# Weight pieces of the attention heads loaded one block earlier, last value stores waited for later, batch 0 transposed first

## What was changed

Three things. (1) The last waits on the value stores move from the end of the context block to the end of the value block. (2) In the value block the transposes go through all four column chunks of batch 0 first, then batch 1; a value weight chunk is split beside each of the first four; and the first value product waits for five free banks' worth of work in place of all eight. (3) Four of the five first weight pieces of the heads block are loaded during the value block, once its own weights are split. The heads block uses the four places that `weights_in` has, with a table `PLACE`; query piece 1 keeps place 3 to itself, is loaded ahead of the output pieces and is split in slot -9 in place of -7.

```diff
--- before.py
+++ after.py
@@ -155,7 +155,7 @@
         s_rooted, s_norm = k.sem("rooted1"), k.sem("norm1_steps")
 
         s_k = [k.sem(f"keys_stored{i}") for i in range(2)]
-        s_v = [k.sem(f"values_stored{i}") for i in range(2)]
+        s_v = k.values_stored = [k.sem(f"values_stored{i}") for i in range(2)]
         NB = len(bank)
         LC = B * L // 512
         s_first = [k.sem(f"ctx_first_rows_in{i}") for i in range(KC)]
@@ -226,7 +226,6 @@
                                      kv[:, a, :, 1, :]).then_inc(s_wv, 16)
             for i in range(2):
                 sp.wait_ge(s_k[i], len(key_turns) // 2 * 2 * 16)
-                sp.wait_ge(s_v[i], LT // 2 * 16)
             sp.wait_ge(s_wv, 16 * KC)
 
         @block.gpsimd
@@ -361,6 +360,8 @@
         bk = k.sb("k_bias", [P, G], F32, c)
         s_c = k.sem("attn_consts_in")
 
+        first_in = {("w", a): k.sem(f"h_in_w{a}") for a in (0, 1, 2, 4)}
+
 
 
         with ExitStack() as c2:
@@ -393,9 +394,17 @@
                 with nc.allow_non_contiguous_dma(reason="bias columns"):
                     sp.dma_start(bq[:, :], io["bq"].rearrange("(h p) -> p h", p=P)).then_inc(s_c, 16)
                     sp.dma_start(bk[:, :], io["bkv"].rearrange("(g s p) -> p g s", g=G, s=2)[:, :, 0]).then_inc(s_c, 16)
+                sp.wait_ge(s_wl, KC)
+                kw = io["wkv"].rearrange("(k p) (g s d) -> g s p k d", p=P, g=G, s=2)[0, 0]
+                qw = io["wq"].rearrange("(k p) (g h d) -> g h p k d", p=P, g=G, h=QPG)[0]
+                for place, a, src in ((0, 0, kw), (3, 1, qw[0]), (2, 2, qw[1]), (1, 4, qw[3])):
+                    sp.dma_start(k.stage[:, place, :].rearrange("p (k d) -> p k d", k=KC), src)\
+                        .then_inc(first_in["w", a], 16)
                 sp.wait_ge(s["free"], len(WTURNS))
                 sp.dma_start(w8.rearrange("w p k e -> p w k e"), wT[:, :, :, :]).then_inc(s["out"], 16)
                 sp.wait_ge(s_c, 48)
+                for stored in k.values_stored:
+                    sp.wait_ge(stored, LT // 2 * 16)
                 sp.wait_ge(s["out"], 16)
 
             @block.tensor
@@ -411,7 +420,7 @@
                     last.then_inc(s["tr"], 1)
 
                 for i in range(n_tr):
-                    kc, b = divmod(i, B)
+                    b, kc = divmod(i, KC)
                     if i >= NB:
                         pe.wait_ge(s_free, i - NB + 1)
                     for j in range(TB):
@@ -421,7 +430,7 @@
                 pe.wait_ge(s_wl, KC)
                 for t in range(NT):
                     i = n_tr + t
-                    pe.wait_ge(s_free, n_tr if t == 0 else i - NB + 1)
+                    pe.wait_ge(s_free, i - NB + 1)
                     for q in range(KC):
                         last = three_pass(nc, bank[i % NB][:, :], YT[0][:, q, t * P:t * P + P],
                                           YT[1][:, q, t * P:t * P + P], WV[0][:, q, :], WV[1][:, q, :],
@@ -434,9 +443,9 @@
             @block.scalar
             def _(act):
                 for i in range(n_tr):
-                    kc, b = divmod(i, B)
-                    if i % 2:
-                        nc.scalar.activation(WV[0][:, i // 2, :], wv[:, i // 2, :], ACT.Copy).then_inc(s_wh, 1)
+                    b, kc = divmod(i, KC)
+                    if i < KC:
+                        nc.scalar.activation(WV[0][:, i, :], wv[:, i, :], ACT.Copy).then_inc(s_wh, 1)
                     act.wait_ge(s_pe, i + 1)
                     nc.scalar.activation(YT[0][:, kc, b * T:b * T + T], bank[i % NB][:, :],
                                          ACT.Copy).then_inc(s_hi, 1)
@@ -473,11 +482,10 @@
                     clip_out(nc, b16[i % 2][:, 0:512], wT[:, w, kc, :], -127.0, 127.0).then_inc(s["free"], 1)
 
                 for i in range(n_tr):
-                    kc, b = divmod(i, B)
-                    if i % 2:
-                        q = i // 2
-                        dve.wait_ge(s_wh, q + 1)
-                        nc.vector.tensor_tensor(WV[1][:, q, :], wv[:, q, :], f32(WV[0][:, q, :]),
+                    b, kc = divmod(i, KC)
+                    if i < KC:
+                        dve.wait_ge(s_wh, i + 1)
+                        nc.vector.tensor_tensor(WV[1][:, i, :], wv[:, i, :], f32(WV[0][:, i, :]),
                                                 ALU.subtract).then_inc(s_wl, 1)
                     dve.wait_ge(s_hi, i + 1)
                     sl = slice(b * T, b * T + T)
@@ -501,7 +509,7 @@
                         evacuate(2 * (t - W_AFTER) + 1)
 
 
-        heads_block(k, c, VF, YT, pos, bq, bk)
+        heads_block(k, c, VF, YT, pos, bq, bk, first_in)
 
 
 class Plan:
@@ -566,7 +574,7 @@
     return v if v > 0 else None
 
 
-def heads_block(k, c, VF, YT, pos, bq, bk):
+def heads_block(k, c, VF, YT, pos, bq, bk, FIRST_IN):
 
 
 
@@ -603,9 +611,11 @@
     s = {n: k.sem("h_" + n) for n in names.split()}
 
 
-    STAGED = [("w", 0), ("o", 0), ("o", 1), ("o", 2), ("o", 3), ("w", 1), ("w", 2), ("w", 3), ("w", 4)]
-    s_piece = {i: k.sem(f"h_in_{i[0]}{i[1]}") for i in STAGED}
-    assert len(STAGED) == PIECES + QPG and len(STAGED) % 3 == 0
+
+    STAGED = [("w", 0), ("w", 1), ("o", 0), ("o", 1), ("o", 2), ("o", 3), ("w", 2), ("w", 3), ("w", 4)]
+    PLACE = dict(zip(STAGED, (0, 3, 1, 2, 0, 1, 2, 0, 1)))
+    s_piece = {i: FIRST_IN[i] if i in FIRST_IN else k.sem(f"h_in_{i[0]}{i[1]}") for i in STAGED}
+    assert len(STAGED) == PIECES + QPG
     s_off = [sum((m + 1) * P for m in range(i)) for i in range(TB)]
 
 
@@ -619,7 +629,7 @@
     sequence = sorted(start, key=lambda i: start[i] % PER)
     assert len(sequence) % 2 == 0
 
-    SPLIT = {("w", 0): -10, ("o", 0): 22, ("o", 1): 23, ("o", 2): 24, ("o", 3): 25, ("w", 1): -7, ("w", 2): -4,
+    SPLIT = {("w", 0): -10, ("o", 0): 22, ("o", 1): 23, ("o", 2): 24, ("o", 3): 25, ("w", 1): -9, ("w", 2): -4,
              ("w", 3): -1, ("w", 4): 2}
     SPLIT_V = tuple(QPG * TB * b + 3 for b in range(B))
     OUT_HI = 13
@@ -636,8 +646,10 @@
             what, a = piece
             i = STAGED.index(piece)
             mine = (turn[0], turn[1] + (what == "w"))
-            for j in range(i - 3, i - len(STAGED), -3):
+            for j in range(i - 1, i - len(STAGED) - 1, -1):
                 before = STAGED[j]
+                if PLACE[before] != PLACE[piece]:
+                    continue
                 other = (turn[0], turn[1] - (j < 0) + (before[0] == "w"))
                 if pipe.exists(other):
                     if before[0] == "w":
@@ -653,13 +665,13 @@
             else:
                 src = io["wq"].rearrange("(k p) (g h d) -> g h p k d", p=P, g=G, h=QPG)[bass.ds(g, 1), a - 1]
             if what == "o":
-                sp.dma_start(stage[:, i % 3, :], src.rearrange("a p n -> p (a n)")).then_inc(s_piece[piece], 16)
+                sp.dma_start(stage[:, PLACE[piece], :], src.rearrange("a p n -> p (a n)")).then_inc(s_piece[piece], 16)
             else:
-                sp.dma_start(stage[:, i % 3, :].rearrange("p (k d) -> p k d", k=KC),
+                sp.dma_start(stage[:, PLACE[piece], :].rearrange("p (k d) -> p k d", k=KC),
                              src.rearrange("a p k d -> p (a k) d")).then_inc(s_piece[piece], 16)
 
         for piece in STAGED:
-            if piece[0] == "w":
+            if piece[0] == "w" and piece not in FIRST_IN:
                 load((-1, 0), piece)
         with sp.Fori(0, G - 1) as g:
             for piece in STAGED:
@@ -761,7 +773,7 @@
         def high(turn, piece):
             what, a = piece
             act.wait_ge(s_piece[piece], count(turn, 16, 16))
-            src = stage[:, STAGED.index(piece) % 3, :]
+            src = stage[:, PLACE[piece], :]
             if what == "w":
 
                 if (v := earlier(turn, NQK, a - PIECES + 1)) is not None:
```

## What the kernel has to compute

```python
# B, T, E = 2, 512, 512; G, QPG, D = 4, 4, 128
q = (x @ wq + bq).reshape(b, t, G, QPG, D).transpose(0, 2, 3, 1, 4)
kv = (x @ wkv + bkv).reshape(b, t, G, 1, 2 * D).transpose(0, 2, 3, 1, 4)
k, v = (kv[..., :D], kv[..., D:])
q, k = q + pe, k + pe
scores = jnp.einsum('bgqtd,bgksd->bgqts', q, k) / math.sqrt(D)
probs = jax.nn.softmax(jnp.where(causal, scores, -jnp.inf), axis=-1)
out = jnp.einsum('bgqts,bgksd->btgqd', probs, v).reshape(b, t, G * QPG * D)
x = x + out @ wo      # with x normalised by _layernorm ahead of it
...
# then cross-attention on ctx (keys and values from xwk, xwv) and the feed-forward part
```

## The kernel as it stood

| what | value |
|---|---|
| median of 3 runs | 1022.06 us (1021.43 to 1022.07) |
| profiled execution: its own time, and its span | 1021.23 us, 1019.2 us |
| PE (TensorE matmul) busy | 918.9 us, 90% of the span |
| DVE (VectorE) busy | 710.0 us, 70% |
| ACT (ScalarE) busy | 587.8 us, 58% |
| POOL (GpSimd) busy | 310.2 us, 30% |
| context block, value block, heads block begin at | 0, about 130, about 170 us |
| granted TensorE clock, mean | 0.963 |

### Profiler output for the unedited kernel

How to read it: one execution, slowest core, us unless ns; L and a number is a source line. 1 busy time by engine, 2 the same in 40 slices (tenths; PEclk the granted TensorE clock), 3 DMA queues, 4 the chain that set the end, 5 groups by cost and what they waited for, 6 DMA issues and landing times. The chain is left out here.

```text
span 1019.2 us, 17037 instructions
## 1 busy us (share of the span) xinstructions
PE 918.9 (90%) x5600; PEld 678.1 (67%) x5614; DVE 710.0 (70%) x1607; ACT 587.8 (58%) x1192; POOL 310.2 (30%) x224
## 2 busy tenths in 40 slices
PE   6988877798999899989998559999999999978898
PEld 5866665586888788878877436666666666643444
DVE  3422653687776776767685568888888889766894
ACT  3337231455444544545452357887888888767774
POOL 0013000000000000000000117889888989527740
PEclk9999878998999999999999878999999999989999
DMA  5798642102000210011000499877698652068001
GB/s 181 261 397 314 218 117 83 42 1 63 22 11 1 62 31 0 21 41 31 0 11 1 97 334 244 213 187 174 186 258 199 162 165 64 1 129 161 1 12 73
DMA packets 94292, 116.36 MB, mean 114 GB/s; under 512 B 32672, under 2 KB 61984, under 8 KB 94112
## 3 DMA queue, kind: packets, MB, share of 16 engines
q1 hardware_dynamic: 84640, 82.67, 30.1%
q0 software_dynamic: 9024, 31.99, 9.5%
q10 hardware_dynamic: 576, 1.05, 0.4%
HBM read 83.18 MB, written 26.21 MB: 107 GB/s over the span
## 5 line engine op out<-in xcount | busy, mean ns | idle before, releaser
L1566 DVE CUSTOM_DVE_ANT_0 xprobs<-xscore,mask_half 128x1024 f32<-128x1024 f32 x128 | 155.1, 1214 | 6.2 <-PE xscore L1408 5.9
L1143 POOL TENSOR_SCALAR norm<-norm,row_inv_scale 128x512 f32<-128x512 f32 x8 | 5.4, 690 | 483.1 <-DVE row_inv_scale L1190 483.1
L1489 ACT ACTIVATE xprobs<-xprobs,xneg_max 128x1024 f32<-128x1024 f32 x128 | 146.2, 1142 | 2.2 <-DVE xneg_max L1566 2.2
L1421 PE MATMUL xtrans<-identity,xprobs 128*128 128x128 f32 x1024 | 135.5, 276 | 3.1 <-ACT xprobs L1489 1.1
L1421 PEld LDWEIGHTS xtrans<-identity,xprobs 128*128 128x128 f32 x1024 | 118.9, 142 | 24.9 <-ACT xprobs L1489 7.2
L808 ACT ACTIVATE probsT_hi<-trans_bank 128x128 fp32r<-128x128 f32 (+3 forms) x128 | 55.2, 431 | 133.7 <-PE trans_bank L726 74.9
L1577 DVE COPY xprobsT<-xtrans 128x512 f32<-128x512 f32 x128 | 88.4, 691 | 40.6 <-issue 22.7
L1500 ACT ACTIVATE xprobsT<-xtrans 128x512 f32<-128x512 f32 x128 | 76.4, 597 | 57.2 <-PE xtrans L1421 55.7
L1408 PE MATMUL xscore<-packed_k,packed_q 128*128 128x512 f32 x256 | 98.1, 468 | 9.3 <-PEq L1042 8.1
L798 ACT ACTIVATE probs<-probs,neg_max 128x512 f32<-128x512 f32 (+3 forms) x128 | 71.8, 561 | 44.3 <-DVE neg_max L895 41.5
L1360 POOL TENSOR_SCALAR ffn_weight_rows<-ffn_weight_rows 128x1024 f32<-128x1024 f32 x24 | 87.4, 3642 | 2.2
(11 more groups left out here) (250 smaller groups left out, 2163.4 us busy)
## 6 DMA issues: line engine op xcount, KB each, us to landing
packed_k<-keys_split SPq DMA_DIRECT2D x32, 512.0 KB, 12.9
packed_q<-queries_split SPq DMA_DIRECT2D x28, 256.0 KB, 6.6
keys_split<-key_hi SPq DMA_DIRECT2D x16, 256.0 KB, 4.7
keys_split<-key_lo SPq DMA_DIRECT2D x16, 256.0 KB, 6.0
ctx_rows<-in_wg POOLq DMA_DIRECT2D x8, 512.0 KB, 9.4
ctx_rows<-in_wu POOLq DMA_DIRECT2D x8, 512.0 KB, 7.0
values_scratch<-value_out SPq DMA_DIRECT2D x16, 256.0 KB, 2.3
ctx_rows<-in_wd POOLq DMA_DIRECT2D x8, 512.0 KB, 7.6
```

What stands on the lines that cost most here:

```text
L1421: last = nc.tensor.transpose(p_t[hp][:, h2, t * P:t * P + P], S[u % 2][:, (2 * hp + h2) * HT + t, lb * P:lb * P + P], k.ident[:, :])
L1489: nc.scalar.activation(sl, sl, ACT.Exp, bias=nmax[:, u % 2, i:i + 1], scale=-1.0, accum_out=den[:, u % 2, i:i + 1]).then_inc(s["exp"], 1)
L1566: nc.vector.tensor_tensor_reduce(S[u % 2][:, i, :], p_s[i % 2][:, :], mask[UNITS[u][1]][:, i % HT, :], -1.0, BIG, ALU.add, ALU.min, nmax[: ...
```

## Timing with the edit

New time over old: 0.975, so faster.

The changed kernel took 998.33 us (median of 4 runs, 996.22 to 1001.24) beside 1022.07 us (1021.43 to 1025.51) for the kernel before. The ratio is 0.975 with a 95% interval of 0.9724 to 0.9777, which is 996.5 us (993.9 to 999.3) on 1022.07. The forecast was 1004.5 us with a range from 998 to 1012.

The account below looks back on a forecast made before the run. The prediction took the kernel as bound by starts, TensorE idling at two block starts and each head-group turn. Terms 2.0 + 2.4 + 4.0 + 9.1 = 17.5 us gave 1004.5 us, range 998 to 1012.

Parts of the forecast that it names:

- the turns: Heads block, turns of the head groups: waits of 4.5 and 6.1 us removed, less 1.5 us, gaining 9.1 us.
- given back to VectorE: At the group turns: 1.5 us of the gain deducted because VectorE is nearly full there.
- the low clock: First group turn: TensorE's clock is low after the 4.47 us wait; named, with no size of its own.
- The starts of the two blocks: Start of the value block and of the heads block: terms of 2.0, 2.4 and 4.0 us, together 8.4 us.
- Not waiting for the last value store: Start of the value block: without the wait for that store to land, the block starts about 2.0 us earlier.
- Batch 0 first: Value block: the first value product needs about four fewer of twelve splits on VectorE, gaining 2.4 us.
- The two first projections: Start of the heads block: 2.5 us of landing and the second projection's 1.52 us split wait go, together 4.0 us.
- the landing: First projection of the heads block: 2.5 us of its 6.73 us wait goes, as the piece is already there.
- The strongest counter-argument: Turns: VectorE is the limit, the moved split delays scores, early issues delay the integer store; about 1026 us; slower: 0.02.

Follow-up runs that it names:

- the filler: Kernel before, with twelve unused products added on TensorE at each of the three group turns, ahead of the wait for query piece 1's split: 1018.72 us, ratio 0.9958.
- the second trace: Trace from running the unmodified changed kernel once more: 996.95 us (4 runs), ratio 0.9749; the trace's span is 996.1 us.
- the first trace: Profiled execution from the first measurement of the changed kernel (median 998.33 us): 1001.24 us, span 999.2 us.

## Afterwards

### Why the prediction was right in direction and too small in size

- **Main cause.** At each turn of the head groups TensorE stood before the projection of query head 0 and waited for VectorE's half of the split of query piece 1, which was queued behind the key projection's addition, the rest of an attention output and a split of an output piece. Moving this one split two slots earlier in the pipeline, from slot -7 to slot -9, made about 17 us of the gain. With this split alone put back the kernel took 1014.8 us, and with it moved 996.95 us on the same chip (1022.75 us before). Of these 17.9 us the traces place 15.3 at the turns, 1.5 at the second projection, and 1.1 ahead of the first projection, where the split plays no part.
- **The step that failed: the turns, forecast at 9.1 us, measured 15.5.** The prediction counted the three waits (4.47, 3.03 and 3.07 us, 10.6 together) and took off 1.5 us as given back to VectorE. In the traces the gain of the score tiles grows by 7.4, 3.2 and 4.9 us at the three turns: 15.5 us. Two things were wrong in that term: the low clock behind the waits was put at nothing, and the 1.5 us were taken off without cause. Beyond the waits 4.9 us were gained, 4.7 of them at the two turns where the clock had been low. Near the end of the block 1.4 us more were gained, which the prediction did not have and which the split does not make.
- **The low clock was named and not priced.** In the kernel before, the granted clock fell to 0.5 of full speed, which is 1.2 GHz, during the wait at turn 1, and it was still 0.55 in the last 2 us stretch before 256 us. It fell again at turn 3 (0.50 from 441 to 443 us), while at turn 2 it stayed at 1.00. What each step gained beyond its wait fits that: 2.9 us at turn 1, 1.8 at turn 3, 0.2 at turn 2. With the wait left in place and filled with 36 products of no use, the clock stayed at 1.00 and the kernel took 1018.72 us against 1022.75, the gains falling at turns 1 and 3 (3.3 and 1.5 us) and not at turn 2. At turn 1 matmuls followed each other at 0.43 us in place of 0.23 from 249.98 to nearly 256 us. The Trainium skill, "TensorE: Matmul & The Clock Gate", section "HAM oscillation — how this bites in real kernels", prices a throttled stretch at half its length. By this rule of the Trainium skill those 5.8 us or so cost 2.9 us, an estimate. The trace agrees, as the gain beyond the wait at turn 1 was 2.9 us.
- **Nothing was given back to VectorE.** It looked nearly full at the turns, but its 5.36 us of idle time behind turn 1 was itself a wait for TensorE's late and slow projection. With the clock kept high by the filler it was 2.72 us, and after the change the same instruction had no idle time before it. The stretch was a ring in which each engine waited for the other, and breaking it at one point freed both.
- **The 1.4 us near the end came from the clock alone.** There TensorE waits 2.0 us for a split of queries both before and after. Behind that wait the clock fell to 0.50 before, and stayed at 1.00 after. With the new heads block and the old value block it fell again (0.50 from 517 to 519 us) and this gain was missing. With the split alone put back, and in the kernel before with the filler, it stayed at 1.00 and the 1.4 us were there. So this part came by luck and not from the moved split; what settles whether the clock falls was not tried.
- **The starts of the two blocks were right in sum, and partly by luck.** Forecast were 8.4 us; the first score tile of the heads block starts 8.45 us earlier, or 9.2 us beside a context block that happened to end 0.7 us later in that trace. In the second trace it is 8.4 us in the same way. Not waiting for the last value store gave 2.0 us, as forecast (from the start of the last value addition to TensorE's start in the next block: 3.6 us before, 1.6 after).
- **Batch 0 first gave 2.9 us in place of 2.4, and in another way.** The prediction took the first value product to need four fewer splits on VectorE. In the traces it starts 0.15 us after the ninth split in place of the twelfth (the eight that it reads, and one more that frees its bank), which is 1.7 us. The other 1.1 us come from VectorE starting sooner in the block, 0.6 us behind TensorE in place of 1.75, as a split of the value weights now comes first. The clock is not the cause: with the split of query piece 1 put back, it was at 0.50 from 129 to 131 us, beside the transposes, and the first value product still came 6.33 us after the start of the block, as in the kernel after at 1.00 (9.18 us before). The rest of the block gave 0.9 us more in the first trace, where the clock stayed at 1.00 in the first value products, and 0.2 us in the second, where it fell to 0.50 as before.
- **The two first projections gave 3.4 us in place of 4.0.** The first gained the 2.4 us of the landing. The second gained 1.0 in place of 1.5, as the key projection ahead of it ran at low clock for longer (5.4 us in place of 4.6 from its start to VectorE's addition). The Trainium skill, "DMA: Bandwidth & Descriptors", section "Rules for kernel authors", advises to issue a transfer early and wait for its semaphore late. The 2.4 us of the landing and the 2.0 us of the store agree with it.
- **A loss that the prediction did not have.** The cross-attention, untouched by the change, waited 3.7 us for a transfer of keys in one trace and 1.7 us in the other, and gave back 4.3 and 1.3 us. The changed kernel's runs scatter from 995.9 to 1001.2 us. That this wait makes the scatter is likely and not shown.
- **The strongest counter-argument failed as well.** It held that VectorE and not the split limits the turns, so that splitting earlier would delay the scores, and that the early loads would hold up the store of the integer weights. The moved split did cost the score tile just ahead of each turn 0.6 us of its gain, but this was won back within two tiles, and no tile started later than before. The store of the integer weights was issued 5.05 us earlier, as much as the work ahead of it.

### What to carry to other kernels

When one engine idles just ahead of a wait and the other just behind it, price the ring and not one wait, and do not deduct the second engine's load: look at what its own idle time is released by. Add to each TensorE wait the stretch of low clock behind it, half the length of the rows at granted clock 0.5, and expect that part to appear or vanish with small shifts. To price the clock by itself, fill the wait with products that a later one overwrites.

### What was not expected of the hardware

A wait of almost the same length lowered the clock once and not another time: 3.07 us at turn 3 did, 3.03 us at turn 2 did not. With the split put back 2.88 us at turn 2 did. The same 2.0 us near the end did in two of six traces. More work on TensorE (36 products, 2.8 us by estimate at each turn from 0.23 us between the starts of two) made the kernel 4.3 us faster. The strided load of the key bias, 2 KB in all, kept SyncE busy issuing for 7.7 us before and 8.0 us after, in front of the early piece loads; they were still in time. What made it so long is open: the strided load of the query bias ahead of it, 8 KB, shows 0.65 us before and 0.37 us after.
